# Ordering the queries with GpSimd ahead of the 32x32 relative-position matmuls

### Which function is being tuned?

```python
q = shape(x @ w_q.T); k = shape(x @ w_k.T); v = shape(x @ w_v.T)    # 16 heads of 8
q, k = rotary(q) / sqrt(8), rotary(k)
scores = einsum('bhqd,bhkd->bhqk', q, k)
rel_idx = clip(pos[None, :] - pos[:, None], -32, 32) + 32
rel = rel_emb[rel_idx]
scores = scores + einsum('bhqd,qkd->bhqk', q, rel)
scores = where(causal, scores, -1e18)
attn = softmax(scores)
ctx = einsum('bhqk,bhkd->bhqd', attn, v) + einsum('bhqk,qkd->bhqd', attn, rel)
out = ctx @ w_o.T
x = x + ga * out
```

### What was edited?

For pairs one to seven GpSimd copies the query tile of the pair (128 x 2048, bfloat16) into a tile `ordered` in which the blocks of one query offset are neighbours, and `relative_scores` reads its moving operand from there with a step of one element instead of 32. Pair 0 reads as before. The place in the PSUM bank that each matmul writes, with a step of 8 words, is unchanged. `ordered` lies where the shared expert's weights `W1S` lie, so these are now loaded at the start of the last pair's transfers, with a semaphore of their own. The load of queries and keys of pair i + 2 is issued from `context_in(i - 1)`, right behind the 32 relative stores, instead of at the head of the next `pair_moves`.

```diff
--- before.py
+++ after.py
@@ -242,6 +242,8 @@
         restart = R.take(NE)
         reach = R.take(E * KT).rearrange("p (e k) -> p e k", e=E)
         rows0 = R.take(NT * RW)
+        ordered = arena[:, R.at:R.at + REL * P // 4].bitcast(BF16).rearrange("p (q m) -> p q m", m=P // 2)
+        assert REL * P // 4 <= W1W
         W1S = R.take(W1W)
         cmp, cmpd = [arena[:, R.at + k * LIST * E:R.at + (k + 1) * LIST * E] for k in range(2)]
         assert 2 * LIST * E <= 9 * GE
@@ -328,6 +330,8 @@
         s_wm = [sem("s_wm0"), sem("s_wm1")]
         s_lg = sem("s_lg")
         s_el = sem("s_el")
+        s_ord = sem("s_ord")
+        s_w1s = sem("s_w1s")
         s_cnt = sem("s_cnt")
         s_oh = sem("s_oh")
         s_w = [[sem(f"s_w{m}{k}") for k in range(2)] for m in range(2)]
@@ -597,7 +601,7 @@
                                     .rearrange("d (h s t c) a -> d h s t c a", s=2, t=2, c=2)
                                     [:, :, s, t, c, :]).then_inc(s_rst, 16)
 
-            def context_in(j):
+            def context_in(j, then=None):
 
                 for k in range(2):
                     sp.wait_ge(s_cst[k], 16 * 8 * (j + 1))
@@ -606,6 +610,9 @@
                 wait(sp, s_dr, j)
                 sp.dma_start(DN[:, :], values[:, HD, :].rearrange("h (s q) -> h s q", s=8)).then_inc(s_din, 16)
                 store_relative(j)
+                if then:
+                    sp.wait_ge(s_r2, (then[0] - 1) * 24)
+                    load_pair(*then)
                 sp.wait_ge(s_dr, j + 1)
                 sp.dma_start(sD[j].rearrange("h (s q) -> (h s) q", s=8), DR[:, :]).then_inc(s_dst, 16)
                 if j >= 2:
@@ -619,21 +626,24 @@
                 sp.dma_start(DB[:, :], sD[j].unsqueeze(1).to_broadcast([H, HD, CH])).then_inc(s_db, 16)
 
             def pair_moves(i, k, last=False):
-                if not last:
+                if i == 1:
                     sp.wait_ge(s_r2, i * 24)
                     load_pair(i + 1, 1 - k)
+                elif last:
+                    sp.wait_ge(s_gen, NP * BG)
+                    sp.dma_start(W1S[:, :], A["w1s"]).then_inc(s_w1s, 16)
                 store_values(i - 1)
                 move_maxima(i, k, 0)
                 move_maxima(i, k, 1)
                 load_values(i)
-                context_in(i - 1)
+                context_in(i - 1, then=(i + 2, k) if i + 2 < NP else None)
 
             load_values(0)
             load_pair(1, 1)
             for dst, src in ((Wr1[:, :], A["wr1"]), (Wr2[0:33, :], A["wr2"]), (br1[0:32, :], A["br1"]),
                              (iota1[:, :], A["iota"]), (rowid[:, :, :], A["rowid"]), (steps[:, :, :], A["steps"]),
                              (below[:, :], A["below"]), (restart[:, :], A["restart"]), (reach[:, :, :], A["reach"]),
-                             (woT1[:, :], A["woT1"]), (W1S[:, :], A["w1s"])):
+                             (woT1[:, :], A["woT1"])):
                 sp.dma_start(dst, src).then_inc(s_wm[1], 16)
             move_maxima(0, 0, 0)
             move_maxima(0, 0, 1)
@@ -784,6 +794,14 @@
                     nc.gpsimd.tensor_tensor(LO[:, k, w, :], src[:, c % 2, :], HI[:, k, w, :], ALU.subtract
                                             ).then_inc(s_lo, 1)
 
+            def order_queries(i, k):
+
+                pool.wait_ge(s_in[k], 16 * (i + 2 - k))
+                if i > 1:
+                    pool.wait_ge(s_gen, i * BG)
+                nc.gpsimd.tensor_copy(ordered[:, :, :], QG[k][:, :, :].rearrange("p g (b q) -> p q (g b)", q=REL)
+                                      ).then_inc(s_ord, 1)
+
             beside = PT.rearrange("p h c q -> p c h q")
             beside = bass.AP(beside.tensor, beside.offset, [list(beside.ap[0]), [1, PX * HS]])
 
@@ -794,6 +812,7 @@
                 pool.wait_ge(s_ex, i * 24 + 24)
                 nc.gpsimd.tensor_copy(beside[0:REL, PQ * HS:PX * HS], beside[0:REL, S * HS:(S + REL) * HS]).then_inc(s_nb, 1)
 
+            order_queries(1, 1)
             pool.wait_ge(s_ex, 1)
             nc.gpsimd.memset(beside[REL:2 * REL, PQ * HS:PX * HS], 0.0)
             nc.gpsimd.memset(beside[2 * REL:3 * REL, PQ * HS:PX * HS], 0.0)
@@ -816,6 +835,8 @@
                 if i == NP - 1:
                     nc.gpsimd.memset(RT1[32:33, :, :], 1.0).then_inc(s_one, 1)
                     pool.wait_ge(s_one, 1)
+                if 1 <= i < NP - 1:
+                    order_queries(i + 1, 1 - i % 2)
                 if i >= 2:
                     context(i - 2)
                     residual1(i - 2)
@@ -1058,7 +1079,7 @@
                     nc.scalar.activation(HM1[:, c % 2, b, :], bank[b][:, :], ACT.Silu,
                                          bias=W1S[:, 2 * I1 + b:2 * I1 + b + 1]).then_inc(s_sact, 1)
 
-            act.wait_ge(s_wm[1], 16 * 11)
+            act.wait_ge(s_wm[1], 16 * 10)
             features(2)
             values_out(NP - 1, (0, 1))
             features(3)
@@ -1514,7 +1535,7 @@
                 join_halves(i, 1)
                 row_maxima(i, 1)
                 inverse_deviations(3, 0, 5)
-                dve.wait_ge(s_wm[1], 16 * 11)
+                dve.wait_ge(s_wm[1], 16 * 10)
                 normalise1(0)
                 normalise1(1)
                 link(v.tensor_scalar(cum[:, 0, :], iota1[:, :], float(TOK // P), None, ALU.mult))
@@ -1970,6 +1991,8 @@
 
                 if g == 0:
                     pe.wait_ge(s_in[k], (i + 2 - k) * 16)
+                    if i:
+                        pe.wait_ge(s_ord, i)
                 if g >= 2:
                     pe.wait_ge(s_bl, i * BG + g - 1)
                 elif not isinstance(i, int) or i > 1:
@@ -1978,7 +2001,10 @@
                     pe.wait_ge(s_bl, BG - 1 + g)
                 kind = g // 4
                 out = bank[5 + g % 2][:, :].rearrange("p (g b x) -> p g b x", g=PH, x=8)[:, :, 0:BLK - kind, :]
-                queries = QG[k][:, :, :].rearrange("p g (b q) -> p g b q", q=REL)[:, :, kind:BLK, :]
+                if i:
+                    queries = ordered[:, :, :].rearrange("p q (g b) -> p g b q", g=PH)[:, :, kind:BLK, :]
+                else:
+                    queries = QG[k][:, :, :].rearrange("p g (b q) -> p g b q", q=REL)[:, :, kind:BLK, :]
                 for x in range(8):
                     q = g % 4 * 8 + x
                     first = BX - 32 * kind - q
@@ -2102,7 +2128,7 @@
 
             def project(j):
 
-                pe.wait_ge(s_wm[1], 16 * 11)
+                pe.wait_ge(s_wm[1], 16 * 10)
                 pe.wait_ge(s_cx, j + 1)
                 for t in range(TPC):
                     ins = mm(project_bank(j)[:, t * D:(t + 1) * D], C1[:, j % 2, t * P:(t + 1) * P], woT1[:, :],
@@ -2238,6 +2264,7 @@
             def shared_up(c, blocks=range(KB1)):
                 if c == 0:
                     pe.wait_ge(s_hT, 3 * NC + 7)
+                    pe.wait_ge(s_w1s, 16)
                 for b in blocks:
                     if c:
                         pe.wait_ge(s_sact, (c - 1) * KB1 + b + 1)
```

### What did one profiled run look like?

How to read it: one execution, slowest core, us unless ns; L and a number is a source line. 1 busy time by engine, 2 the same in 40 slices (tenths; PEclk the granted TensorE clock), 3 DMA queues, 4 the chain that set the end, 5 groups by cost and what they waited for, 6 DMA issues and landing times.

```text
span 853.4 us, 26029 instructions
## 1 busy us (share of the span) xinstructions
PE 776.7 (91%) x10367; PEld 544.6 (64%) x10367; DVE 582.9 (68%) x1640; ACT 374.3 (44%) x731; POOL 261.2 (31%) x258
## 2 busy tenths in 40 slices
PE   5689899999998988999999998988899799999996
PEld 4477565666655554566656564555576589998986
DVE  7486786666687897888979897986565723333315
ACT  3664112222226522465564562747666344444430
POOL 2590000000066640001211211114677434444540
PEclk9796899999997985789969798988999989999999
DMA  7710033336601884224423423222231447877838
GB/s 213 276 51 1 1 113 105 109 108 207 208 0 32 258 257 126 66 32 124 114 35 110 104 53 108 52 58 71 59 97 54 155 140 233 260 224 241 244 113 271
DMA packets 106752, 108.48 MB, mean 127 GB/s; under 512 B 48540, under 2 KB 92524, under 8 KB 105692
## 3 DMA queue, kind: packets, MB, share of 16 engines
q1 hardware_dynamic: 102332, 98.18, 39.5%
q0 software_dynamic: 4320, 8.89, 3.0%
HBM read 82.51 MB, written 44.45 MB: 149 GB/s over the span
## 4 chain that ended last, share of the span: by engine, by line
PE 57%; DVE 18%; DMA 8%; issue 5%; POOL 4%; ACT 4%; SPq 3%; POOLq 0%; DVEq 0%; ACTq 0%
PE bank L2328 6%; DVE sb_arena L1457 6%; PE bank L2338 6%; PE bank L1930 6%; PE bank L1919 6%; PE bank L1931 6%; PE bank L1987 4%; PE bank L2013 3%; PE bank L2068 3%; PE bank L2036 2%; DMA sb_arena<-in_w 2%; ACT sb_arena L1011 2%; PE bank L2248 2%; PE bank L2258 2%; PE bank L2381 1%
## 5 line engine op out<-in xcount | busy, mean ns | idle before, releaser
L1457 DVE TRANSPOSE_TENSOR_REDUCE sb_arena<-bank 128x16 f32<-128x512 f32 x192 | 120.5, 686 | 12.7 <-PE bank L2036 11.3
L1011 ACT ACTIVATE sb_arena<-bank 128x512 f32<-128x512 f32 x192 | 101.8, 627 | 50.3 <-PE bank L2036 50.3
L1102 ACT ACTIVATE sb_arena<-bank,sb_arena 128x256 f32<-128x256 f32 (+1 forms) x160 | 62.2, 448 | 86.0 <-PE bank L2328 85.4
L937 ACT ACTIVATE sb_arena<-bank 128x512 f32<-128x512 f32 x64 | 38.2, 597 | 140.5 <-PE bank L1931 140.5
L842 POOL DMA_INDIRECT expert_results<-sb_arena x71 | 67.9, 957 | 85.4 <-DVE sb_arena L1777 60.1
L1919 PEld LDWEIGHTS bank<-sb_arena 128*128 128x128 f32 x512 | 67.8, 196 | 40.6 <-issue 28.0
L1919 PE MATMUL bank<-sb_arena 128*128 128x128 f32 x512 | 70.4, 281 | 9.0 <-DVE sb_arena L1283 9.0
L1283 DVE TENSOR_TENSOR sb_arena<-sb_arena,bank 128x512 f32<-128x512 f32 x64 | 43.7, 685 | 47.6 <-ACT sb_arena L937 47.5
L2328 PE MATMUL bank<-sb_arena 128*128 128x256 f32 (+1 forms) x320 | 70.9, 365 | 3.4 <-DMA sb_arena<-in_w 2.4
L1347 DVE SCALAR_TENSOR_TENSOR sb_arena<-bank,sb_arena 128x128 f32<-128x128 f32 x256 | 71.6, 343 | 2.1 <-PE bank L1919 2.0
L834 POOL DMA_INDIRECT dispatched_rows<-sb_arena x64 | 63.7, 995 | 22.5 <-issue 17.7
(11 more groups left out here) (286 smaller groups left out, 1359.2 us busy)
## 6 DMA issues: line engine op xcount, KB each, us to landing
sb_arena<-in_w SPq DMA_DIRECT2D x40, 578.0 KB, 4.8
dispatched_rows<-in_padding SPq DMA_DIRECT2D x8, 2064.0 KB, 9.5
sb_arena<-q_parts SPq DMA_DIRECT2D x8, 512.0 KB, 5.7
sb_arena<-k_parts SPq DMA_DIRECT2D x8, 512.0 KB, 6.7
context_rel<-sb_arena SPq DMA_DIRECT2D x256, 8.0 KB
sb_arena<-expert_results SPq DMA_DIRECT2D x16, 256.0 KB, 6.0
sb_arena<-dispatched_rows SPq DMA_DIRECT2D x31, 129.0 KB, 2.3
q_parts<-sb_arena SPq DMA_DIRECT2D x24, 128.0 KB, 3.3
```

Source lines behind the costliest of these rows:

```text
L1011: nc.scalar.activation(dst, src, ACT.Exp).then_inc(s_ex, 1)
L1457: v.tensor_reduce(dst.rearrange("p h b -> p (h b)"), ring(i, 1, r)[:, :].rearrange("p (b c) -> p b c", c=32), AX, ALU.max, apply_transpose ...
```

### How long did it take before?

| | us |
|---|---|
| median of 3 runs | 850.94 (850.2 to 855.24) |
| the profiled execution, its own time | 855.23 |
| its span in the profile | 853.4 |
| TensorE matmuls busy | 776.7 (91%) |
| VectorE busy | 582.9 (68%) |
| ScalarE busy | 374.3 (44%) |
| GpSimd busy | 261.2 (31%) |
| share of line 1987 in the chain that ended last | 4% |

### What was predicted before the run?

In attention's second round TensorE, ScalarE's exponentials and VectorE's bank copies hand over to each other. Gains of 0.5 us behind the projection and 0.5 at the double bank, over 7 pairs, take 7 us off 850.9: 844 us, range 836 to 853.

### Did it help?

Change in run time: +0.81%.

The changed kernel took 856.85 us (median of 22 runs, 849.1 to 865.65), the kernel before 850.17 us beside it (22 runs, 845.74 to 855.24). The ratio is 1.0081, with a 95% interval of 1.006 to 1.0102: about 7 us slower. Medians here are of all runs and ratios of the undisturbed ones, so the two can differ a little. The profiled execution took 856.01 us, its span is 854.2 us.

The account below looks back on a forecast made before the run.

Parts of the forecast that it names:

- the transfers: Pair's load starts some 3 us earlier; relative context lands some 6 us later, with about 9 us to spare before the projection.
- seven GpSimd copies: Added copies of 2048 columns, 2 to 5 us each, on idle GpSimd, needed only in the second round: no cost.
- its rival, in which the reads give nothing: The write with a step of 8 words holds bias matmuls at 32 ns; 853 us, no separate chance given.
- The gain of the reads: Bias matmuls without the 32-element step: a bank from 1.05 to about 0.5 us, 31 us of TensorE, 7 us at the end.
- seven double banks: Two bias banks in a row, 1.76 us, with VectorE idle before and ScalarE after: 0.5 us gained per pair.
- ScalarE's four exponentials of 2.1 us: After each part's bias the next scores wait for these, so one bank of 1.05 us hides beneath them.

### Why was the prediction wrong?

It said 844 us, and the kernel became about 7 us slower. Two of its steps failed, and one, the transfers, held as far as the runs tell.

**The main cause, missed: the copies cost the time.** The prediction said that seven GpSimd copies would cost nothing, since GpSimd is idle there and TensorE needs them late. It looked at when GpSimd is free, and not at whom its reading keeps waiting; only beside its rival, in which the reads give nothing, did it name copies beside VectorE, as one part of some 2 us. A copy reads SBUF for 3.6 us. VectorE's join of the half maxima, an elementwise maximum of two small tiles in SBUF, was held each of the four times that it started inside a copy, and ended within 0.1 us of the copy's end. In the changed kernel four joins took 2.28, 2.85, 2.75 and 1.53 us instead of 0.23; all joins from 320 to 560 us took 12.0 us instead of 4.2. They stand on the path: TensorE waits for the join before it transposes the maxima, and from 400 to 540 us it waited 9.7 us for eight joins instead of 1.7. With the copies for pairs two to seven left out, and all else of the change kept, the kernel took 850.75 us, a ratio to the kernel before of 0.9996 (0.9965 to 1.0027), where the changed kernel has 1.0081 (1.006 to 1.0102): the copies cost about 0.85%, 7 us, and the join time fits that. That it is the reading is shown by fills in place of copies: GpSimd was as busy (two times 1.80 us), the join beside them took 0.23 us, and the ratio of 1.0016 (0.9983 to 1.0049) lies clear of the changed kernel's. That the hold ends with one instruction is shown by copies in eight pieces: no join over 0.69 us.

The attention stretch alone shows it too, with one profiled execution for each kernel. From the second join of pair zero to that of pair six it took 201.8 us in the kernel before and 206.0 us in the changed kernel, at the same granted clock of 0.83 (columns: start and end, length, busy time of TensorE matmuls, weight loads, VectorE, ScalarE and GpSimd, granted clock, DMA share, GB/s):

```profile
331.83:533.63 201.80, 191.98 (x5652) 119.84 (x5652) 167.81 (x301) 107.86 (x192) 31.47 (x28) 0.83 0.33 79
```

```profile
330.29:536.27 205.98, 187.37 (x5684) 113.97 (x5684) 175.06 (x302) 106.73 (x192) 53.18 (x35) 0.83 0.33 78
```

The same stretch took 201.3 us without copies for pairs two to seven, 201.4 us with the copies behind the join, 201.5 us with the copies in eight pieces, and 201.5 us with neither copies nor the new reads. With the copies and the old reads it took 210.1 us. With fills it took 204.5 us, though none held a join.

The trace of the kernel before already had the sign. One of its joins took 0.73 us instead of 0.23, and ended with a context addition of GpSimd, 388.68 + 1.27 = 389.95 us:

```profile
388.68 1.27 POOL L803 TENSOR_TENSOR sb_arena<-sb_arena 128x512 f32<-128x512 f32 x1 [6.31 <-DMA sb_arena<-context_rel]
```

```profile
389.30 0.73 DVE L1464 TENSOR_TENSOR sb_arena<-sb_arena 128x64 f32<-128x64 f32 x1
```

The Trainium skill says as much in "SBUF — State Buffer", in the section on the two separate sides: GpSimd and VectorE share a pair of SBUF ports by an exclusive lock, held for the whole instruction, and a VectorE operation with two SBUF inputs contends for it only with a GpSimd operation that reads SBUF. The traces agree in each part: 2.85 us beside a copy, 0.23 us beside a fill, and four reductions that read PSUM in 2.51 us beside a copy, as elsewhere.

**The gain of the reads was mis-sized, by more than half.** The prediction took a bank of 32 matmuls from 1.05 us to about 0.5, which would be 31 us of TensorE time over 56 banks, and 7 us at the end. The step of 32 elements did cost time, as it said, but almost only at the full clock. The stretches of single banks (32 matmuls) and of two banks in a row (64 matmuls), here with the busy time of these matmuls and their weight loads alone, kernel before:

```profile
333.95:335.00 1.05, 1.05 (x32) 0.77 (x32) 0.50 0.00 0
430.07:431.11 1.04, 1.03 (x32) 0.76 (x32) 1.00 0.07 16
442.20:443.96 1.76, 1.76 (x64) 1.51 (x63) 0.50 0.30 30
507.94:509.67 1.73, 1.72 (x64) 1.47 (x63) 1.00 0.21 21
```

and after:

```profile
330.47:331.51 1.04, 1.04 (x32) 0.77 (x32) 0.50 0.00 0
410.23:411.24 1.01, 1.01 (x64) 0.84 (x63) 1.00 0.10 11
434.79:435.42 0.63, 0.62 (x32) 0.45 (x32) 1.00 0.00 0
443.92:445.63 1.71, 1.71 (x64) 1.47 (x63) 0.50 0.24 31
```

At a granted clock of 1.00, the level of 2.4 GHz, a bank of 64 columns fell from 1.04 to 0.63 us and two banks of 56 columns from 1.73 to 1.01 us. At 0.50, the level of 1.2 GHz, the bank took 1.04 us instead of 1.05 and the two banks 1.71 instead of 1.76. So at the low level the matmuls are hardly faster with neighbouring columns. With the step of 32 a bank takes about the same time at both levels, without it the time follows the clock. Of the seven double banks from 320 to 560 us of the changed kernel, which the prediction had counted for half of its gain, five stood at the low level. In pair three of the changed kernel TensorE had been busy for 4.67 and 4.64 us of each 5 when its clock fell at 443 us:

```profile
433.00:438.00 5.00, 4.67 (x165) 2.92 (x157) 4.90 (x13) 3.95 (x8) 0.00 (x0) 1.00 0.08 11
438.00:443.00 5.00, 4.64 (x182) 2.60 (x170) 4.67 (x13) 4.44 (x10) 1.09 (x1) 1.00 0.45 84
443.00:448.00 5.00, 4.92 (x182) 3.52 (x182) 3.40 (x7) 3.66 (x9) 1.03 (x1) 0.50 0.20 21
```

Over 320 to 560 us the 1792 matmuls with ordered queries kept TensorE 44.0 us instead of 56.9, so 12.9 us came back and not 31. A bank at the full clock stayed at 0.63 us where about 0.5 was expected; whether the write with a step of 8 words accounts for that is not shown, since no run changed it. At the end it is about 3 us: with the copies made, the kernel took 1.0081 of the time of before with the new reads and 1.011 with the old ones; without copies for pairs two to seven 0.9996 with the new and 1.0033 (with none at all) with the old. These differences of 0.3% and 0.4% agree, but each is within its intervals, and the first holds more than the reads: with the old reads the joins were held longer (14.1 us instead of 12.0 in all). That most of the 12.9 us was hidden beneath ScalarE's four exponentials of 2.1 us, as the prediction had it, is likely but not shown by a run.

The Trainium skill, in "SBUF — State Buffer" beside the port map (Door 1), says that SBUF has lines of 16 bytes and that a read which goes to a new line each time pays for it, so that 8 bfloat16 elements are the longest step without loss. Here the step was 32 elements, and the trace agrees at 2.4 GHz (1.04 against 0.63 us) but shows next to no price at 1.2 GHz (1.05 against 1.04 us).

**The transfers, as foreseen not the main cause.** The prediction let the context behind the moved loads come later, but in time. In the changed kernel GpSimd ended the context multiplication at 427.81 + 1.28 = 429.09 us and the projection that needs it began at 436.61 us, 7.5 us later, where the prediction had about 9 us to spare. So in this pair neither the transfers nor the copies cost by way of the context. With only the transfers changed the kernel took 1.0033 of the time (0.9993 to 1.0072), so a small cost of theirs isn't excluded.

**What stays open.** The three kernels that kept GpSimd as busy but spared the joins had ratios of 1.0036 (copies behind the join), 1.0044 (eight pieces) and 1.0016 (fills), each between the 0.9996 without copies and the 1.0081 with them. By these ratios the held joins account for 3 to 5.5 of the 7 us. The rest points to a second, smaller cost of 2 to 4 us of having GpSimd at work there, or to chance; the intervals of about 0.4% either way don't tell. The profiled executions speak in part for chance: in the attention stretch above, where the copies for pairs two to seven are made, the kernels with copies behind the join and in pieces were level with the kernel before, and they lost behind it, with 323.5 and 320.8 us to the end of the span against 319.8 us. But each is a single execution, and the one with fills lost 2.7 us within the stretch. Such executions differ by some us with where the low clock falls: pair three of the kernel before lasted 31.0 us at a mean granted clock of 0.94 and pair four 36.4 us at 0.77.

### What carries over to other kernels?

Before a copy is given to an idle GpSimd, look through VectorE's work of the same stretch for operations with two operands in SBUF, and ask whether one of them is on the path: here a join of 0.23 us beside a copy of 3.6 us lost up to 2.6 us. A small operation that takes 0.73 us once and 0.23 us elsewhere in the trace is such a sign. If the copy must be made, place it where no such operation falls, or cut it into short instructions; both freed the join here, though neither kernel was shown to be faster than the one before. After a change look for a small operation whose mean has grown, and for who waits for it, since the engine's totals barely show it. What a faster matmul is worth has to be read at the granted clock of the stretch where it stands.

### What did the runs show of the hardware?

- A GpSimd copy of 128 x 2048 bfloat16 elements read with a step of 32 takes 3.59 to 3.74 us; in eight pieces 4.43 to 4.51 us; a fill of the same tile 1.80 us.
- A VectorE maximum with two SBUF operands ends with the GpSimd copy that it meets (up to 3.43 us for one of 0.23 us), also with a GpSimd addition that reads SBUF (0.73 us), isn't touched by a GpSimd fill (0.23 us), and waits at most one piece when the copy is in pieces (0.69 us).
- VectorE's reductions of PSUM banks are not held by the copy: four took 2.51 us beside it.
- 32 matmuls of 32x32 with 64 columns took 1.04 us with a read step of 32 elements and 0.63 us with neighbouring columns at the full clock, 1.05 and 1.04 us at half of it; 64 matmuls of 56 columns took 1.73 and 1.01 us at the full clock, 1.76 and 1.71 us at half of it.
